# Mask transfers by single rows, keys 0 split before the mask comparisons, and another order of the first transfers

## What was changed

The masks are loaded with eight transfers of one row for each partition in place of four of two rows. GpSimd no longer sends the parts of the mask row to the scratch in HBM before it splits keys 0; ScalarE does, after it has copied values 0. SyncE copies the keys' second third, the near queries and the last third before it waits for that scratch. VectorE splits the near queries ahead of the check for large masks in place of after it.

```diff
--- before.py
+++ after.py
@@ -1015,9 +1015,9 @@
                 if r == 0:
                     sp.dma_start(mask_base, mask0[:, 0:1, :].broadcast_to([B, S // RG, S2]))\
                         .then_inc(s["compare_in4"], 16)
-                sp.dma_start(mask_all[:, 2 * r:2 * r + 2, :],
-                             mask0.rearrange("b (g q) k -> (b g) q k", q=RG)[:, 2 * r:2 * r + 2, :])\
-                    .then_inc(s[f"compare_in{r}"], 16)
+                for row in (2 * r, 2 * r + 1):
+                    sp.dma_start(mask_all[:, row, :], mask0.rearrange("b (g q) k -> (b g) q k", q=RG)[:, row, :])\
+                        .then_inc(s[f"compare_in{r}"], 16)
 
             def load_next_mask(sp):
 
@@ -1102,12 +1102,12 @@
                             load_compare(sp, r)
                         stack(sp, 0, 0)
                         load_ctx(sp, 1)
+                        stack(sp, 0, 1)
+                        sp.wait_ge(zeroed, 1)
+                        stack_near_q(sp)
+                        stack(sp, 0, 2)
                         sp.wait_ge(mask_out, 48)
                         stack_mask(sp, 0)
-                        sp.wait_ge(zeroed, 1)
-                        stack_near_q(sp)
-                        stack(sp, 0, 1)
-                        stack(sp, 0, 2)
                         load_ctx(sp, 2)
                         sp.wait_ge(s["large_checked"], 1)
                         for th in range(TH):
@@ -1148,11 +1148,6 @@
                     if L == 0:
                         first_gpsimd(pool)
                     norm_pool(pool, q)
-                    if L == 0:
-                        pool.wait_ge(mr_split, 5)
-                        for i in range(3):
-                            pool.dma_start(mask_scratch[:, i, :].rearrange("b (j k) -> b j k", j=MJ), mr_part[i])\
-                                .then_inc(mask_out, 16)
 
                     def split(b, th):
 
@@ -1245,6 +1240,10 @@
                     if L == 0:
                         for f in range(3):
                             act_v(act, 0, f, (aux, bank[0], bank[1])[f])
+                        act.wait_ge(mr_split, 5)
+                        for i in range(3):
+                            act.dma_start(mask_scratch[:, i, :].rearrange("b (j k) -> b j k", j=MJ), mr_part[i])\
+                                .then_inc(mask_out, 16)
                         act.wait_ge(s["ones_kept"], 1)
                         stack_q_ones(act, slice(0, QA), s["q_ones_near"])
                     for f in range(2):
@@ -1291,7 +1290,7 @@
 
                     def compare(r):
 
-                        dve.wait_ge(s[f"compare_in{r}"], 16)
+                        dve.wait_ge(s[f"compare_in{r}"], 32)
                         dve.wait_ge(s["compare_in4"], 16)
                         piece = mask_all[:, 2 * r:2 * r + 2, :]
                         first = mask_base[:, None, :].broadcast_to([TR, 2, S2])
@@ -1322,11 +1321,11 @@
                         dve.wait_ge(mr_split, 4)
                         nc.vector.tensor_tensor(mr_part[2], m_left[:, :], mr_part[1], ALU.subtract)\
                             .then_inc(mr_split, 1)
+                    dve_queries(dve, q_near, slice(0, QA), 1, 1)
+                    if L == 0:
                         dve.wait_ge(s["first_rows_in"], 16)
                         check_large(differ, mask_first, 0)
                         dve.wait_ge(s["large_checked"], 3)
-                    dve_queries(dve, q_near, slice(0, QA), 1, 1)
-                    if L == 0:
                         for r in range(1, PIECES):
                             compare(r)
                         dve.wait_ge(s["compare_reduced"], PIECES)
```

## The program it belongs to

```python
q = layernorm(x) @ Wq.T + bq            # x: 16 x 56 x 128
k, v = ctx @ Wk.T + bk, ctx @ Wv.T + bv # ctx: 16 x 1500 x 128
scores = -einsum('bhqd,bhkd->bhqk', q, k) / sqrt(8) + mask[:, None]   # mask: 16 x 56 x 1500
x = x + tanh(g) * einsum('bhqk,bhkd->bhqd', softmax(scores), v)
```

## The kernel as it stood

| what | value |
|---|---|
| median of 3 runs | 1069.36 us (1064.11 to 1070.03) |
| profiled execution, its span | 1067.62 us, 1065.8 us |
| TensorE, VectorE, ScalarE, GpSimd busy | 90%, 60%, 57%, 36% |
| first mask comparison (112x3000, GpSimd idle) | 3.28 us, from 19.35 |
| comparisons 2, 3 and 4, from 29.91 | 3.67, 4.20 and 4.20 us |
| second step of batch 1's maximum scores | starts at 71.09 us |
| granted clock of TensorE in 28 to 48, 48 to 64, 64 to 75 us | 0.50, 0.85, 0.62 of full |
| granted clock in 75 to 100, 100 to 125, 125 to 200 us | 0.70, 0.92, 1.00 of full |

### Its profile

One profiled execution on the slowest core, in us unless ns is written; L12 is line 12 of the kernel. 1 busy time (PEld: TensorE's weight loads), 2 busy tenths in 40 slices (PEclk: granted clock), 3 DMA queues, 4 the chain that ended last, 5 costly groups with the idle time before them and its releaser, 6 DMA issues. The chain is left out here.

```text
span 1065.8 us, 36132 instructions
## 1 busy us (share of the span) xinstructions
PE 958.7 (90%) x15724; PEld 605.5 (57%) x15724; DVE 641.7 (60%) x925; ACT 605.1 (57%) x868; POOL 384.0 (36%) x511
## 2 busy tenths in 40 slices
PE   4248999999999988899967699999999999969998
PEld 3124666666666666454434366666666666735554
DVE  5765666666666666354245666666666666534643
ACT  6025666667667667354323467766666666643543
POOL 2944544455445510021003255544555444000000
PEclk9567999999999999899996699999999999999999
DMA  9885666667666544334513655665456553112342
GB/s 231 184 230 146 181 182 193 173 175 195 186 176 183 162 120 110 107 114 135 151 48 103 176 153 131 161 155 142 119 143 157 145 144 90 44 30 85 102 135 84
DMA packets 123603, 151.34 MB, mean 142 GB/s; under 512 B 20688, under 2 KB 109593, under 8 KB 122994
## 3 DMA queue, kind: packets, MB, share of 16 engines
q1 hardware_dynamic: 121582, 148.35, 51.7%
q10 hardware_dynamic: 1236, 0.45, 0.2%
q0 software_dynamic: 624, 0.17, 0.2%
HBM read 71.32 MB, written 0.67 MB: 68 GB/s over the span
## 5 line engine op out<-in xcount | busy, mean ns | idle before, releaser
L914 DVE TENSOR_REDUCE mx<-ring 120x2 f32<-120x1000 f32 x372 | 446.2, 1199 | 234.3 <-PE ring L637 234.2
L893 ACT ACTIVATE e_sb<-wide 128x896 f32<-128x896 f32 (+1 forms) x384 | 351.9, 917 | 207.7 <-PE wide L671 176.5
L694 PE MATMUL bank<-e_sb,v_sb 128*32 128x168 f32 (+1 forms) x3072 | 191.3, 320 | 4.1 <-ACT e_sb L893 1.7
L637 PE MATMUL ring<-shared,q_all 64*56 64x500 bf16 x1488 | 154.4, 404 | 34.0 <-DVE mx L914 23.9
L671 PE MATMUL wide<-q_all,shared 64*128 64x56 bf16 x6144 | 152.6, 187 | 2.6 <-issue 1.5
L1715 DVE TENSOR_TENSOR u_all<-ffb,e_sb 128x448 f32<-128x448 f32 x128 | 77.2, 636 | 121.9 <-DMA e_sb<-gate_scratch 74.6
L595 PE MATMUL bank<-ctx_sb,w_k 128*128 128x250 f32 x364 | 132.1, 450 | 8.5 <-DMA ctx_sb<-in_ctx_t 6.0
L1167 POOL TENSOR_TENSOR k_f<-k_f,k_hi 128x500 f32<-128x500 f32 x93 | 108.7, 1169 | 67.5 <-ACT k_f L851 61.3
L671 PEld LDWEIGHTS wide<-q_all,shared 64*128 64x128 bf16 x6144 | 109.8, 96 | 35.9 <-issue 4.8
L606 PE MATMUL bank<-w_v,ctx_sb 128*128 128x128 f32 (+1 forms) x696 | 122.9, 300 | 1.4 <-ACT k_f L851 1.4
L1497 PE MATMUL wide<-u_all,w_sb 128*128 128x448 f32 x256 | 118.0, 548 | 3.7 <-DVE u_all L1715 3.7
(11 more groups left out here) (209 smaller groups left out, 745.5 us busy)
## 6 DMA issues: line engine op xcount, KB each, us to landing
shared<-k_hi SPq DMA_DIRECT2D x288, 125.0 KB, 3.1
shared<-k_mid SPq DMA_DIRECT2D x192, 125.0 KB, 3.0
ctx_sb<-in_ctx_t SPq DMA_DIRECT2D x31, 750.0 KB, 5.3
shared<-k_lo SPq DMA_DIRECT2D x96, 125.0 KB, 3.3
mask_sb<-in_mask SPq DMA_DIRECT2D x102, 109.4 KB
ffb<-in_fw SPq DMA_DIRECT2D x32, 256.0 KB, 3.7
w_sb<-in_fw SPq DMA_DIRECT2D x32, 256.0 KB, 2.7
e_sb<-gate_scratch SPq DMA_DIRECT2D x32, 224.0 KB, 3.5
```

The source lines that it names most:

```text
L637: m = nc.tensor.matmul(dst[64 * pp:64 * pp + S, h, 0:TK], q_all[side, 2 * i + pp, q0:q0 + S], k_stack[side, b % NK, 2 * i + pp, cols], sta ...
L694: nc.tensor.matmul(acc[32 * j:32 * j + 32, 0:3 * S], v_sb[0:keys(c), b % 2, c, j, 0:32], e_sb[0:keys(c), c % 3, 4 * S * j:4 * S * j + 3 * ...
L893: nc.scalar.activation(e_sb[0:keys(c), c % 3, :].rearrange("k (p h q) -> k p h q", h=2, q=S), wide[c % 2][0:keys(c), :, 0:4 * TR].rearrang ...
L914: nc.vector.tensor_reduce(out=mx[0:64 + S, b % 2, n // 4, n % 4, :], in_=ring_at(k)[0:64 + S, :, 0:TK], axis=AX, op=ALU.max).then_inc(s["r ...
```

## Measured

New time over old: 1.0061, so slower.

The changed kernel takes 1074.75 us (median of 7 runs) against 1065.76 us (7 runs) of the kernel before. The medians differ by 9.0 us, or 0.8%; the ratio on record is 1.0061, with a 95% interval of 1.0037 to 1.0085. It is slower, by under 1%. The profiled execution took 1074.3 us, its span is 1072.5 us; that of the kernel before took 1067.62 us, so these two differ by 6.7 us only.

The account below looks back on a forecast made before the run. TensorE's work of the batches was taken to set the end, so its early, even start counts: 5.2 us (first step's 0.7 included) plus 1.5 us of clock give 6.7 us, 1069.4 to 1063 us, range 1056 to 1069.

Parts of the forecast that it names:

- The flag near 40.4: Before batch 0: GpSimd splits keys 0 ahead of DVE's mask comparisons, so the flag moves from 42.64, 2.2 us gained.
- Context 1 asked for earlier: Behind the flag: asking for context 1 far earlier removes TensorE's 2.00 us wait, allowing a first step at about 44.
- The first step starts at 47.5: First maximum step of batch 0: from 48.21 to 47.5, 0.7 us gained, as not all the earlier gain is counted.
- The backlog of copies: Ahead of the mask rows: twelve copies of keys 0 (1.5 MB) take 7.5 us at 205 GB/s, partly in idle time.
- The 6.60 us wait for keys 1 goes: First step of batch 1: SyncE's backlog gone, TensorE's next step moves from 71.09 to about 65.9, 5.2 us in all.
- The chain to the end of the shift parts: DVE's shift parts, binding once the keys 1 wait goes: done 17.8 us behind the first step, at 65.3.
- The clock falls less: 64 to 75 us, clock 0.62 of full before: without the 6.60 us pause it falls less, an estimated 1.5 us.
- The rival of slower: Backlog delays mask rows and keys 1 by 7.5 us; first step at 53, nothing won back, 1075 us; slower 0.08.

## Review

### Why the prediction was wrong

The forecast was 1063 us, 0.6% faster; measured were 1074.75 against 1065.76 us, 0.8% slower by the medians (ratio 1.0061). The forecast started from 1069.4 us, the median of three runs; with seven it is 3.6 us lower, so what has to be compared is 6.7 us of gain with 9.0 us of loss. The main cause: the first maximum step of batch 0 starts at 59.23 us in place of 48.21, because the mask rows that it needs reach the stacked keys late. Two parts of the change do this, and each holds the step when the other is taken back:

- SyncE's new order puts twelve copies of keys 0 (two thirds of them, 1.5 MB) and the near queries ahead of the mask rows. With GpSimd as the sender in the otherwise whole change, the stores were not waited for, but the rows were issued only at 50.31 and the step started at 61.87; the kernel took 1072.53 us against 1067.63. With ScalarE's stores made quick (cut in 16 rows and 1), the rows were issued at 45.69 and the step still started at 58.83, behind DMA engines busy at 1.16 to 1.17; there the last to land were the ones of the mask queries, not the rows.
- ScalarE sends the stores of 17 rows, and they were waited for until 53.52 us where GpSimd's had been until 40.85. With SyncE's order alone put back, the rows could be issued at 46.68 and the step started at 53.71; the kernel took 1073.74 us against 1067.63. In the kernel before, with ScalarE as the sender and keys 0 split at once as the only edit, the step started at 55.31 and the kernel took 1075.18 us against 1067.63.

In the changed kernel they add up in one wait: the copies fill the engines to 49 us and slow the stores, which landed 6.8 us later than with the old order (53.52 for 46.68).

With both put back, the step started at 50.65 and the kernel took 1068.87 us against 1066.76, ratio 1.0019 (0.9988 to 1.0050). With the sender alone put back it took 1.0049 of before (1.0019 to 1.0079), with the order alone 1.0060 (1.0034 to 1.0087). The intervals overlap, so it is the starts in the traces, of one execution each, that carry the split: of the 8.9 us by which the fold of batch 2 is late, the order alone put back gave 2.9 us, the sender alone nothing (that execution ran 2 to 3 us late from its first 17 us on), both 6.8. The last 2.1 us lie in the parts that were left in; which of them has them was not tried.

Step by step:

- The flag near 40.4, 2.2 us gained. The mechanism was right and the size was off. The three comparisons took 3.28 us each, as reckoned, but the flag stood at 41.19, 1.45 us earlier. GpSimd's split had moved beside VectorE's parts of the mask row, and those were done at 27.65 where they had been at 24.4; of these 3.2 us, 0.8 were left when the comparisons began (30.69 for 29.91).
- Context 1 asked for earlier takes away TensorE's 2.00 us. It didn't: asked for at 23.12 in place of 35.17, it landed behind the masks and keys, and TensorE waited 2.16 us. At most 0.6 us could have gone: in six other kernels where context 1 was there in time, TensorE still stood idle for 1.40 to 1.48 us at this place, with no transfer to wait for.
- The first step starts at 47.5. This is the step that failed, by 11.7 us. The backlog of copies was named and priced at 7.5 us, of which the sum charged 3.5 to the step (44 to 47.5) and booked the rest to idle time behind 42 us; in the trace, the engines were full to 49 us. That the stores themselves might land later has no term in the sum, although another engine sends them and the copies now run beside them: they were waited for until 53.52 in place of 40.85.
- The 6.60 us wait for keys 1 goes. It went, but that the shorter backlog did it is not shown. With SyncE's old order the wait was 4.50 us where the first step started at 50.65 and 4.67 us at 53.71, and it was gone where the step started at 58.74: a late first step gives the copies time, whatever the order, and in no kernel with the new order did the step start before 58.8. From the first step to the second step of batch 1 the changed kernel needs 20.0 us, before 22.9. The sum had 18.4. The chain to the end of the shift parts took 18.9 us where 17.8 were taken, and VectorE's reduction behind it took the rest.
- The clock falls less, 1.5 us. No row stood behind this term, and the clock fell more. TensorE idled 12.2 us ahead of the first step, and the granted clock was 0.50 of full (1.2 GHz) from 48.2 to 64 us, where the kernel before had 0.85, and 0.59 from 64 to 75 (0.62 before). Of the twelve maximum steps of batch 0, nine took 0.62 us or more each and the others less; before, eight took 0.40 and four 0.63.
- The rival of slower, a first step at 53 and 1075 us, came within 0.3 us of the time by luck. Its 1075 were 5.6 us above a starting point that was 3.6 us too high, against 9.0 us measured. Its delay was too small (53 for 59.23; its own terms, 44 and 7.5 us, give 51.5) and it had nothing won back, where 3.0 us were by the loop's first scores, 0.9 of them lost again by the fold of batch 2.

The stores' slowness on ScalarE's queue is a matter of shape. They write 17 rows (16 batches and one of the next layer) from 102 partitions. Sent by ScalarE they kept 1.2 of 16 engines busy (133 packets in 4 us, 7.7%) with nothing else in flight, and the third issue was held for 14.0 us. Cut in 16 rows and 1 they moved 338 packets in 4 us (15.9%) beside SyncE's traffic, and in the kernel before with ScalarE as the sender the rows could be issued at 37.89 in place of 47.05. The Trainium skill, page "DMA: Bandwidth & Descriptors", section "Why a DMA increments its semaphore by 16 and not by 1", says that a transfer gets the largest number of engines up to 16 that divides the slowest dimension on both sides; that is 1 for 17 rows and 16 for 16 rows of 96 partitions. The trace is close to that with its 1.2 engines for the 17 rows. GpSimd's own stores of the same 17 rows aren't so slow (502 packets and 40.8% of 16 engines in 4 us, with the order and the sender both put back). The section says that on trn2 some direct copies of GpSimd's queue get 16 engines all the same, and this would fit.

### What to carry to other kernels

Before an order of transfers is changed, list what the next matrix step waits for and see that each of these stands ahead of the bulk in its queue; bytes that aren't needed yet delay those that are as long as the engines are full. A transfer that moves to another engine's queue has to be priced anew, and a count of rows like 17 in its outer dimension is worth trying in two cuts, 16 and the rest. Here that sped up the transfer but not the kernel, as long as something else still held the same step. When an engine becomes free earlier, look at what it starts next and which short instruction of another engine that will lie beside.

### What the runs showed that was not expected

VectorE's write of 3 x 896 bf16 elements took 0.44 us with GpSimd idle, 4.49 us beside the first of GpSimd's two fills (128 x 6000 f32, 5.1 us each) and 10.38 us when it started with them, and it then held back the maximum steps, which need the ones. Nothing but a wait that puts the fills behind it took the kernel with cut stores from 1.0086 of before to 0.9962 (0.9935 to 0.9989), and its first step from 58.74 to 47.87. In the kernel before, GpSimd's lateness (fills at 46.55, the write at 42.75) had kept the two apart. The Trainium skill, page "SBUF — State Buffer", section "SBUF: two separate sides", says that GpSimd shares a port pair with VectorE, for VectorE's instructions in a two-port mode among others, as an exclusive lock, held for a whole instruction while the other engine blocks. The trace agrees in the 4.49 us, which end 0.2 us behind the first fill; in the 10.38 us the write waited out both fills, not only one.

In the changed kernel the write took 4.49 us, so its ones left ScalarE's queue at 45.82. Whether they would have held the step by themselves there was not tried.

That this last kernel is 0.4% faster than the one before stays unexplained. Its fold of batch 2 is 0.6 us later than before, and in the traces its gain (1.1 us at the last fold) first appears between 406 and 586 us, a stretch that its edit doesn't touch and in which every other traced kernel also gained on the one traced execution of the kernel before.
